# Softplus of the second chunk on GpSimd, the first decay factors between two norms, and another order of the experts' layers

**Profiler page.** How to read it: one execution, slowest core, us unless ns; L and a number is a source line. 1 busy time by engine, 2 the same in 40 slices (tenths; PEclk the granted TensorE clock), 3 DMA queues, 4 the chain that set the end, 5 groups by cost and what they waited for, 6 DMA issues and landing times. The chain is left out here.

```text
span 1881.9 us, 21900 instructions
## 1 busy us (share of the span) xinstructions
PE 1193.2 (63%) x7072; PEld 518.3 (28%) x7072; DVE 1426.9 (76%) x2371; ACT 1085.5 (58%) x1985; POOL 629.3 (33%) x364
## 2 busy tenths in 40 slices
PE   4115377855785478638873788377846773883883
PEld 2002132232223222313232323232222222322773
DVE  4796888878887887889878888888878873602685
ACT  3333557674777378636864676657675762672330
POOL 2363325423351335231533153325422441000344
PEclk9556688977897789868995889679977896897997
DMA  2430633055304631271217140733054303102551
GB/s 58 153 135 11 196 66 123 19 192 99 115 27 156 135 106 36 102 188 44 98 38 219 35 131 13 222 66 124 18 194 88 123 20 85 22 1 81 151 135 47
DMA packets 88344, 182.13 MB, mean 97 GB/s; under 512 B 15442, under 2 KB 42894, under 8 KB 88238
## 3 DMA queue, kind: packets, MB, share of 16 engines
q1 hardware_dynamic: 85950, 174.27, 32.4%
q0 software_dynamic: 1408, 3.29, 0.7%
q10 hardware_dynamic: 880, 3.28, 0.6%
HBM read 143.61 MB, written 36.86 MB: 96 GB/s over the span
## 5 line engine op out<-in xcount | busy, mean ns | idle before, releaser
L1145 DVE TENSOR_TENSOR_SCAN hst<-dA,PS 128x800 f32<-128x800 f32 x256 | 466.1, 1821 | 115.1 <-ACT dA L851 95.1
L887 ACT ACTIVATE probs<-PS 128x400 f32<-128x400 f32 x800 | 341.8, 524 | 101.5 <-PE PS L1448 100.5
L851 ACT ACTIVATE dA<-dt_rep,a_sb 128x775 f32<-128x775 f32 x256 | 242.7, 951 | 172.4 <-DVE hst L1145 168.0
L1448 PE MATMUL PS<-q_stack,k_stack 99*128 99x400 bf16 (+1 forms) x896 | 234.4, 355 | 89.4 <-ACT probs L887 47.3
L877 ACT ACTIVATE probs<-PS 128x400 f32<-128x400 f32 x400 | 201.7, 504 | 137.2 <-PE PS L1415 115.3
L1138 DVE TENSOR_TENSOR PS<-u_rep,b_rep 128x800 f32<-128x800 f32 x256 | 267.7, 1046 | 16.4 <-DMA u_rep<-u_dram 5.7
L733 POOL TENSOR_TENSOR dt_sb<-hst,c_rep 128x800 f32<-128x800 f32 x88 | 165.5, 1881 | 340.4 <-DVE PS L1138 340.4
L1172 DVE CUSTOM_DVE_ANT_0 probs<-PS,probs 128x400 f32<-128x400 f32 x400 | 219.2, 573 | 45.7 <-issue 18.7
L733 POOL TENSOR_TENSOR sp_l<-hst,c_rep 128x800 f32<-128x800 f32 x88 | 165.6, 1881 | 153.9 <-DVE PS L1138 134.2
L1433 PE MATMUL PS<-probs,v_ext 128*32 128x400 f32 (+1 forms) x1792 | 200.6, 525 | 14.5 <-DVE o_raw L1193 8.9
L1414 PE MATMUL PS<-k_stack,q_stack 96*128 96x400 bf16 (+1 forms) x448 | 143.9, 357 | 97.1 <-DVE k_neg L1167 97.1
(11 more groups left out here) (214 smaller groups left out, 1894.8 us busy)
## 6 DMA issues: line engine op xcount, KB each, us to landing
b_rep<-b_dram SPq DMA_DIRECT2D x64, 400.0 KB, 3.8
c_rep<-c_dram SPq DMA_DIRECT2D x64, 400.0 KB, 4.0
dt_rep<-dt_dram SPq DMA_DIRECT2D x64, 400.0 KB, 6.1
u_rep<-u_dram SPq DMA_DIRECT2D x64, 400.0 KB, 6.4
q_stack<-parts_dram SPq DMA_DIRECT2D x96, 100.0 KB, 5.4
k_stack<-parts_dram SPq DMA_DIRECT2D x96, 100.0 KB, 6.8
dt_dram<-dt_sb SPq DMA_DIRECT2D x16, 400.0 KB, 3.6
u_dram<-sp_l SPq DMA_DIRECT2D x16, 400.0 KB, 3.5
```

The lines of the kernel that those rows point to most:

```text
L851: nc.scalar.activation(dA[:, i % 2, :].rearrange("p (j t) -> p j t", t=T)[:, :, 1:T], dt_rep[:, gi, :].rearrange("p (j t) -> p j t", t=T)[ ...
L887: nc.scalar.activation(probs[:, j % NPROB, :], bank(4 + j % 3, HALF), ACT.Exp, scale=ATT_SCALE).then_inc(probs_ready.sem, 1)
L1145: nc.vector.tensor_tensor_scan(hst[:, i % 2, :], dA[:, i % 2, :], dbu, 0.0, ALU.mult, ALU.add).then_inc(scan_done.sem, 1)
L1448: last = nc.tensor.matmul(bank(4 + j % 3, HALF)[strip], k_stack[:, h, kt * P:kt * P + strip.stop - strip.start], q_stack[:, h, q0:q0 + HAL ...
```

**Starting point.**

- three runs, us: 1883.29, 1883.69, 1889.07 (median 1883.69)
- profiled execution, us: 1883.54 (its span 1881.9)
- mean granted TensorE clock: 0.82
- VectorE busy: 1426.9 us (76%)
- TensorE matmul busy: 1193.2 us (63%)
- ScalarE busy: 1085.5 us (58%)
- GpSimd busy: 629.3 us (33%)
- GpSimd product of state and C (L733), one: 1.88 us

**Computes.**

```python
xc = silu(conv(x @ W_in))                       # 256 channels: two chunks of 128
dt = softplus(dt_in @ W_dt + b_dt)
dA = exp(dt * A)                                # per channel and state (16)
dBu = (dt * xc) * B                             # u = dt * xc
h = dA * h + dBu                                # scan over the 32 steps of T
y = sum_s(h * C)
out = ((y + xc * D_skip) * silu(z)) @ W_out     # then an RMS norm, added to x
t = t + relu(softmax(q k^T) v @ proj_w + proj_b)  # q, k, v from a layer norm of t
# experts: two of 8 are chosen per sample
h = gelu(f @ W1[e] + b1[e]); y = h @ W2[e] + b2[e]
t = t + layernorm(f + sum_e(w_e * y))
```

**Modification.**

- `low_part(1)` and `dt_and_u(1)` (five operations on 128 x 800) leave VectorE's front. Where attention runs beside the scan, GpSimd does them in step 9, and SyncE stores dt and u of the second chunk after that instead of in the front.
- GpSimd's buffers `g` 4 and 5 are the two halves of `conv_acc` in the first half of the steps, since dt and u of the second chunk are then still needed.
- On ScalarE the first two exponentials `dA` of the next sample stand between the two norms of the front instead of at the start of the steps.
- TensorE runs the first layer of the next sample's experts ahead of the second layer of this one, unrolled over the 8 samples.

```diff
-        g = [dt_sb[:, 0, :], sp_l[:, 0, :], xd[:, :], lnT[:, :], dt_sb[:, 1, :], sp_l[:, 1, :]]
+        def g(i):
+            last_two = (conv_acc[:, 0, :], conv_acc[:, 1, :]) if i < NSTEP // 2 else (dt_sb[:, 1, :], sp_l[:, 1, :])
+            return (dt_sb[:, 0, :], sp_l[:, 0, :], xd[:, :], lnT[:, :], *last_two)[i % NGB]
...
 # SyncE, front
+                    store_dt_and_u(f, 0)
...
+                    if m is None:
+                        store_dt_and_u(f, 1)
-                    sp.wait_ge(du_out[1].sem, du_out[1].at(f, 32))
 # SyncE, steps
                         if rnd == NSG:
+                            sp.wait_ge(du_out[1].sem, du_out[1].at(m, 32))
...
+                    if n is not None and m is not None and rnd == NBB + 1:
+                        store_dt_and_u(m, 1)
...
 # GpSimd
+            def softplus_of_second_chunk(m):
+                low, e, ln, dt = sp_e[:, 0, :], sp_e[:, 1, :], sp_l[:, 1, :], dt_sb[:, 1, :]
+                pool.wait_ge(sp_exp.sem, sp_exp.at(m, NC_))
+                pool_order.after(pool, 0, nc.gpsimd.tensor_scalar(low, e, 1.0, 1.0, ALU.add, ALU.subtract))
+                pool_order.after(pool, 0, nc.gpsimd.tensor_tensor(low, e, low, ALU.subtract))
+                pool.wait_ge(dt_relu1.sem, dt_relu1.at(m, 1))
+                pool_order.after(pool, 0, nc.gpsimd.tensor_tensor(dt, dt, low, ALU.add))
+                pool.wait_ge(sp_ln.sem, sp_ln.at(m, NC_))
+                nc.gpsimd.tensor_tensor(dt, dt, ln, ALU.add).then_inc(dt_ready.sem, 1)
+                pool.wait_ge(dt_ready.sem, dt_ready.at(m, NC_))
+                nc.gpsimd.tensor_tensor(ln, dt, xc[:, 1, :], ALU.mult).then_inc(u_ready.sem, 1)
...
+                        if n is not None and i == MAX_FROM:
+                            softplus_of_second_chunk(m)
...
 # ScalarE, front, between the two norms; decay(m, i) is the old body of the steps
                     norm_apply(norm2, t2, f_tok).then_inc(ln2_ready.sem, 1)
+                if m is None and f is not None:
+                    act.wait_ge(a_ready, 1)
+                if f is not None:
+                    for i in range(2):
+                        decay(f, i)
                 if m is not None:
                     act.wait_ge(ln1_std.sem, ln1_std.at(m, 1))
                     norm_apply(norm1, t1, ln1_tok).then_inc(ln1_ready.sem, 1)
...
 # ScalarE, steps
+                    if m is not None and i >= 2:
+                        decay(m, i)
...
-                                act.wait_ge(u_ready.sem, u_ready.at(m, NC_))
+                                act.wait_ge(u_ready.sem, u_ready.at(m, 1))
...
 # VectorE, front
-                    low_part(1)
+                if m is None and f is not None:
+                    low_part(1, sthen)
                     dt_and_u(1)
...
 # TensorE, experts: first_layer and second_layer are the two halves of the old loop's body
+            first_layer(0)
+            for bt in range(B):
+                if bt + 1 < B:
+                    first_layer(bt + 1)
+                second_layer(bt)
```

More of the change, by code:

```diff
@@ L166, in mamba_attention_moe @@
         lnT = sb("lnT", [P, TOK])
-        g = [dt_sb[:, 0, :], sp_l[:, 0, :], xd[:, :], lnT[:, :], dt_sb[:, 1, :], sp_l[:, 1, :]]
-        NGB = len(g)
+        NGB = 6
+        def g(i):
+            last_two = (conv_acc[:, 0, :], conv_acc[:, 1, :]) if i < NSTEP // 2 else (dt_sb[:, 1, :], sp_l[:, 1, :])
+            return (dt_sb[:, 0, :], sp_l[:, 0, :], xd[:, :], lnT[:, :], *last_two)[i % NGB]
         q_part = sb("q_part", [P, 3, TOK], bf16)
@@ L405, in mamba_attention_moe @@
         dve_order_g = Order(sem("dve_order_g"), 5)
-        dve_order_f = Order(sem("dve_order_f"), 12)
+        dve_order_f = Order(sem("dve_order_f"), 9)
+        dve_order_s = Order(sem("dve_order_s"), 3)
         dve_order_t = Order(sem("dve_order_t"), 4)
@@ L546, in load_u, with store_dt_and_u @@
                 sp.dma_start(u_rep[:, gi, :], by_channel(u_dram[ck, gi * DG:(gi + 1) * DG, :])).then_inc(u_in[gi].sem, 16)
+            def store_dt_and_u(f, ck):
+                sp.wait_ge(dt_ready.sem, dt_ready.at(f, ck + 1))
+                sp.dma_start(dt_dram[ck], dt_sb[:, ck, :]).then_inc(du_out[ck].sem, 16)
+                sp.wait_ge(u_ready.sem, u_ready.at(f, ck + 1))
+                sp.dma_start(u_dram[ck], sp_l[:, ck, :]).then_inc(du_out[ck].sem, 16)
             def norm(f):
@@ L559, in front @@
                     load_c(f, 0)
[L560 to L573, removed]
-                    sp.wait_ge(du_out[1].sem, du_out[1].at(f, 32))
+                    store_dt_and_u(f, 0)
+                    if m is None:
+                        sp.wait_ge(a_ready, 1)
+                    sp.wait_ge(du_out[0].sem, du_out[0].at(f, 32))
+                    for gi in range(NG):
+                        load_dt(f, 0, gi)
+                        load_u(f, 0, gi)
+                    load_b(f, 1)
+                    load_c(f, 1)
+                    if m is None:
+                        store_dt_and_u(f, 1)
                 if n is not None:
@@ L725, in steps @@
                             pool.wait_ge(v_up.sem, v_up.at(n, 1))
-                        if i == 4:
+                        if n is not None and i == 4:
+                            pool.wait_ge(out_up.sem, out_up.at(n, 1))
+                        if i == NSTEP // 2:
                             pool.wait_ge(du_out[1].sem, du_out[1].at(m, 32))
@@ L732, in steps @@
                             pool.wait_ge(dbu_ready.sem, dbu_ready.at(m, i + 2))
-                        nc.gpsimd.tensor_tensor(g[i % NGB], hst[:, i % 2, :], c_rep[:, rnd % NBB, :],
+                        nc.gpsimd.tensor_tensor(g(i), hst[:, i % 2, :], c_rep[:, rnd % NBB, :],
                                                 ALU.mult).then_inc(g_ready.sem, 1)
+                        if n is not None and i == MAX_FROM:
+                            softplus_of_second_chunk(m)
                         if i == SUM_UP_AT + 2:
@@ L838, in front, with decay @@
                                          accum_out=x_mean[:, n:n + 1]).then_inc(fT_ready.sem, 1)
-                if m is None and f is not None:
-                    act.wait_ge(a_ready, 1)
+            def decay(m, i):
+                ck, sg, gi, rnd = step(i)
+                if sg == 0:
+                    act.wait_ge(dt_in[gi].sem, dt_in[gi].at(m, 16 * (ck + 1)))
+                if i >= 2:
+                    act.wait_ge(scan_done.sem, scan_done.at(m, i - 1))
+                nc.scalar.activation(dA[:, i % 2, :].rearrange("p (j t) -> p j t", t=T)[:, :, 1:T],
+                                     dt_rep[:, gi, :].rearrange("p (j t) -> p j t", t=T)[:, :, 1:T],
+                                     ACT.Exp, scale=a_sb[:, ck * NG + gi, sg:sg + 1]).then_inc(dA_ready.sem, 1)
             def steps(n, m, f):
                 for i in range(NSTEP):
[L844 to L853, removed]
+                    if m is not None and i >= 2:
+                        decay(m, i)
                     if n is not None:
@@ L1023, in convolve, with sthen, low_part @@
                     ins.then_inc(conv_done.sem, 1)
-                def low_part(ck):
+                def sthen(ins):
+                    dve_order_s.after(dve, f, ins)
+                def low_part(ck, then):
                     dve.wait_ge(sp_exp.sem, sp_exp.at(f, ck + 1))
-                    fthen(nc.vector.tensor_scalar(lnT[:, :], sp_e[:, ck, :], 1.0, 1.0, ALU.add, ALU.subtract))
-                    fthen(nc.vector.tensor_tensor(lnT[:, :], sp_e[:, ck, :], lnT[:, :], ALU.subtract))
+                    then(nc.vector.tensor_scalar(lnT[:, :], sp_e[:, ck, :], 1.0, 1.0, ALU.add, ALU.subtract))
+                    then(nc.vector.tensor_tensor(lnT[:, :], sp_e[:, ck, :], lnT[:, :], ALU.subtract))
                     relu = (dt_relu0, dt_relu1)[ck]
                     dve.wait_ge(relu.sem, relu.at(f, 1))
-                    fthen(nc.vector.tensor_tensor(dt_sb[:, ck, :], dt_sb[:, ck, :], lnT[:, :], ALU.add))
+                    then(nc.vector.tensor_tensor(dt_sb[:, ck, :], dt_sb[:, ck, :], lnT[:, :], ALU.add))
                 def dt_and_u(ck):
@@ L1075, in front @@
                 if f is not None:
-                    low_part(0)
+                    low_part(0, fthen)
                     dt_and_u(0)
@@ L1295, in sum_states @@
                         last = nc.tensor.matmul(PS[gi * DG:(gi + 1) * DG, at:at + width], fold[:, :],
-                                                g[(rnd * NG + gi) % NGB][:, at:at + width],
+                                                g(rnd * NG + gi)[:, at:at + width],
                                                 start=(sg == 0), stop=(sg == NSG - 1))
@@ L1525, in _ @@
             pe.wait_ge(w_all_ready, 1)
-            with nc.tensor.Fori(0, B // 2) as n:
-                for z in range(2):
-                    pe.wait_ge(e_w1_in[z].sem, e_w1_in[z].at(n, e_w1_in[z].per_turn))
-                    for i in range(TOPK * FC):
```

(22 more changed lines are left out.)

**After the run.** Change in run time: -0.22%.

Over twenty runs each, the changed kernel has a median of 1885.16 us and the kernel before 1888.36 us; the ratio is 0.9978, 95% interval 0.9967 to 0.9988. The ratio compares fast runs alone, so it is not the quotient of the two medians: one run of the changed kernel was slow (2424.96 us, mean granted clock 0.969), and why is not known. The ratio stands for 4.2 us less (2.3 to 6.2; this and every later conversion multiplies a ratio's distance from 1 by 1888 us). Of the three runs from which the forecast started, two (1883.29 and 1883.69 us) lay at the fast end of what the kernel before shows, and with them their median.

The account below looks back on a forecast made before the run. Between samples the end of the VectorE-to-ScalarE chain was taken to set the next scan, and VectorE to bound the experts. Transitions -9 us and experts +4 us summed to -5 us: 1879 us, range 1873 to 1886.

Parts of the forecast that it names:

- The exponentials fit into ScalarE's idle, and the scan then waits for transposes: Between samples: table load and two exponentials fill ScalarE's 2.87 us idle; 1.3 us less in seven transitions, about -9 us.
- VectorE's softplus was not on the path: VectorE's front between samples: the five operations of about 1 us leaving it are not on the path themselves.
- The softplus on GpSimd was put at nothing: GpSimd's max phase: 16.86 us of idle holds five operations of an estimated 1.9 us each; effect nothing.
- The experts' late first output, +4 us: Start of experts: first sample's second layer follows second sample's first layer, 5.57 us less a 1.89 us gap; +4 us, once.
- TensorE's hidden waits: Experts: VectorE bounds the stage, adding the second sample's output without idle, so TensorE's new order hides nothing that counts.
- Late loads of dt: ScalarE ahead of the second norm: waiting for two dt loads loses 2 us in seven transitions, about 1902 us; slower 0.13.
- The forecast time: Whole kernel: 1879 us, range 1873 to 1886; faster by over 0.3% given 0.42, within 0.45, slower 0.13.
- the sum of -5 us: Whole kernel: -9 us from seven transitions, nothing for GpSimd's operations, +4 us from the experts.

Follow-up runs that it names:

- the first four experiments: Against the kernel before: the change with the experts' old order, 1879.05 us; experts' new order alone, 1893.70; two exponentials moved alone, 1877.90; GpSimd's softplus alone, 1884.48.

**Why the sum was near and the time was not.**

Main cause: the changed kernel is 4.2 us faster (2.3 to 6.2 of 1888) because ScalarE does a table load of 1.28 us and two exponentials in an idle stretch ahead of a norm, which takes about 1.2 us off a transition between samples that has attention beside it (there are six), and because TensorE's new order of the experts' layers gives back about half of the gain. With the exponentials moved alone the kernel took 1877.90 us, 10.2 us less (ratio 0.9946, 0.9924 to 0.9967). With all of the change but the experts' order it took 1879.05 us, 8.9 less (0.9953, 0.9935 to 0.9971). With the experts' new order alone it took 1893.70 us, 5.3 more (1.0028, 1.0014 to 1.0042).

- **The exponentials fit into ScalarE's idle, and the scan then waits for transposes: right.** In the changed kernel the norm began where the exponentials ended (990.96 us, no idle), and the scan was released by TensorE. The size was a little off: seven transitions at 1.3 us were put at 9, but only six have attention beside the scan. With that move alone each of the six gave 1.16 to 1.19 us, 7.1 together; the runs' 10.2 us (6.2 to 14.3) allow that. The 0.85 us per exponential were low too: the two took 1.77 us, and the norm began 0.15 us later behind the last scan than before. In the changed kernel's trace only five transitions gave this, and the sixth took 0.9 us more, where TensorE's granted clock was 0.66. The Trainium skill (ScalarE: Activation LUTs, What ACT_TABLE_LOAD costs) puts a table load at about 1283 ns and a switch with its drain at about 2.66 us. The load of 1.28 us agrees; from the end of the norm at 987.96 us to the exponential at 989.28 there are 1.32 us, so no drain is on this path, and the measurement decides.
- **VectorE's softplus was not on the path: right.** VectorE waited 6.82 us for the scan after it had lost that work, 3.42 before, and with GpSimd's softplus alone five of six transitions took 46.86 to 46.89 us, not less than the 46.77 to 46.80 of before.
- **The softplus on GpSimd was put at nothing, since GpSimd has room: the room was there, the reason left out a queue.** The five operations fit into GpSimd's idle, but alone, with its stores moved too, this part took 3.4 us off (0.4 to 6.4; 1884.48 us). SyncE had stood on a store's landing in the first front, with the next sample's load behind it in the same queue. Without that wait the load went out at 61.30 us instead of 69.63, VectorE's wait of 2.59 us was gone, and the tenth scan came 1.6 us earlier. The step that failed was to weigh the moved operations by their engines alone and to leave out the queue that issues their stores. What this is worth in the changed kernel is not shown: with the exponentials alone the kernel took 1877.90 us, with GpSimd's softplus added 1879.05, so there it took nothing off.
- **The experts' late first output, +4 us: right in kind, small in size.** Sample 0's second layer stands behind sample 1's first layer. With the new order alone the first output addition came 28.35 us behind the experts' weights instead of 24.62, that is 3.7 later; the loss by runs was 5.3 us alone (2.6 to 7.9) and 4.7 in the full change. From the weights to the end of the kernel, four traces with the old order took 157.9 to 158.5 us, the new order alone 162.7 and the changed kernel 166.6. In the changed kernel's trace the delay of the first addition was 6.1, with 2.52 us of waiting for loads and a layer of 7.33 us at a granted clock of 0.77. TensorE's hidden waits paid nothing, since VectorE's second addition had no idle before it in either order.
- **The rest of the loss is not settled.** With sample 0's second layer put back ahead of sample 1's first, and the new order only from sample 1 on, the kernel took 1881.59 us, 8.1 less than before (4.9 to 11.3); the first addition came 22.96 us behind the weights, but the second then waited 4.11 us, so the delay moved on by one sample. The three additions that come after a pair of samples were thought to wait for an output store. The steps before them sum to 50.3, 50.4, 50.5 and 51.4 us in four traces with the old order and to 51.5, 51.9 and 52.9 in three with the new one. That loads now run beside the store would fit, but the old order's worst and the new order's best agree, so it is only argued.
- **Late loads of dt, named as the way to a slower kernel (ScalarE stands on them ahead of the norm), did not come.** ScalarE's table load followed the first norm at once, and the exponentials the table load.
- **The forecast time: too low.** 1879 us was worked out as 5 us under a median of three runs, 1883.69. Twenty runs of the kernel before have a median of 1888.36, so the same time means 9.4 us less, more than twice the 4.2 measured; the measured 1885.16 us stands just inside the range of 1873 to 1886. The step that failed most is this base: three runs do not place a kernel whose runs spread from 1881 to 1896 us.
- **That the sum of -5 us lies near the measured -4.2 is in part luck.** The terms were -9 + 0 + 4. Put in one after the other, the runs give -10.2 for the exponentials, +1.3 for GpSimd's softplus on top of them and +4.7 for the experts' order on top of both. The parts alone gave -10.2, -3.4 and +5.3, which add up to -8.3; so the parts do not add, mostly at GpSimd's softplus. The intervals, some 4, 3 and 2.6 us to either side, leave open why.

A part of that spread goes with TensorE's clock. Over the 27 runs of the kernel before that belong to the first four experiments, the time falls as the mean granted clock rises from 0.805 to 0.822, but with a correlation of only -0.46; eight runs at 0.820 and above still took 1884.2 to 1890.8 us. The last attention alone, with the same work, in three traces (span, busy of PE, PEld, DVE, ACT and POOL, granted clock, DMA share, GB/s): the kernel before, the change with the experts' old order, and the new order alone:

```profile
1543.60:1723.96 180.36, 110.19 (x685) 45.97 (x683) 63.41 (x219) 89.19 (x206) 10.91 (x9) 0.83 0.17 35
```

```profile
1534.10:1719.40 185.30, 115.08 (x685) 48.15 (x683) 63.94 (x219) 89.19 (x206) 10.94 (x9) 0.79 0.16 34
```

```profile
1544.60:1734.00 189.40, 120.58 (x685) 51.88 (x683) 64.02 (x219) 88.99 (x206) 10.90 (x9) 0.77 0.15 33
```

ScalarE's work is the same within 0.2 us, and the stage took 180.4 us at 0.83, 185.3 at 0.79 and 189.4 at 0.77: 9 us between these traces, twice the effect that was asked for. There is one trace of each kernel, so whether the lower clock comes with the kernel or with the execution is not shown. The parts of a change this small are read from stages that the change touches, and its worth from many runs.

**What to carry to other kernels.**

A small operation that stands between a result and its consumer only because of its place in an engine's program is worth moving into that engine's idle; work taken off an engine that already waits only lengthens its wait. A pipeline's order that runs one stage ahead delays the first output by that stage, and in a short loop of eight turns that another engine bounds, nothing pays it back. With a moved transfer, look at what stands behind its wait in the same queue, and before forecasting a change of a few parts in a thousand, look at how far single runs spread.

**What the runs showed of the hardware.**

GpSimd's power of 100x8 took 1.64 us in most places. In the second norm of the front it took 3.03 us where VectorE did its softplus beside it, and 3.45 or 1.64 where GpSimd's softplus had replaced that. With GpSimd's softplus alone, the same power beside the same two VectorE operations took 3.45 us in six transitions and 1.64 in one, and there the scan came 1.7 us earlier. With the exponentials in the way the norm no longer waits for the power, and both cases took 45.6 us. The Trainium skill (SBUF — State Buffer, SBUF: two separate sides) says that VectorE with two SBUF inputs and GpSimd hold a shared port in turn, each for a whole instruction. VectorE's product of 0.99 us beside the power is of that kind, but it is shorter than the 1.81 us that were lost, and it stood there in the short case too; the cause stays open.
